# A fused language-model tower: ScalarE's split and TensorE's steps moved in the combine, and the drain moved in the dispatch

### What does this kernel compute?

```python
logits = (jnp.einsum('tzd,ed->tze', x, phi_w) + phi_b).reshape(t, z, n, p)
D = jax.nn.softmax(logits, axis=3)
C = jax.nn.softmax(logits, axis=2)
X_tilde = jnp.einsum('tznp,tzd->npd', D, x)
...
Y = jnp.einsum('tznp,npH->tzH', C, Y_tilde)
```

### What was edited?

In the dispatch, VectorE drains a bank after the shift of the step and one step earlier in its order. In the combine, VectorE multiplies 19 steps behind, not 18; ScalarE copies the high part 21 steps behind, not 18; TensorE takes its products 23 behind, not 22, and goes through its steps in twos: two transposes, two subtractions, then two products. The sums and the reciprocal of a chunk stand one step later. No instruction is added or removed.

```diff
--- before.py
+++ after.py
@@ -1446,12 +1446,12 @@
                 if n > 0:
                     low(n - 1)
             low(MP - 1)
-            for k in range(NS + LAG + 1):
-                done = k - LAG - 1
+            for k in range(NS + LAG):
+                if k < NS:
+                    shift(k)
+                done = k - LAG
                 if done >= 0 and done % MP == MP - 1:
                     drain(done // MP)
-                if k < NS:
-                    shift(k)
                 if 1 <= k <= NS:
                     total(k - 1)
                 if chain_at(k, LOW) is not None:
@@ -1615,7 +1615,7 @@
     JQ = QS // P
     NB = NK // JQ
     EXPS, WEIGHTS, LOADS = 22, 4, 3
-    DIVIDE, LAG = 18, 22
+    DIVIDE, SPLIT, LAG = 19, 21, 23
     with ExitStack() as ctx:
         s = Scope(ctx, nc, "comb")
         sb = s.sb
@@ -1703,17 +1703,20 @@
                     mm.then_inc(S["ymm"], 1)
 
             maxima(0)
-            for k in range(NK + LAG):
+            for k in range(0, NK + LAG + 1, 2):
                 c, j = k // ST, k % ST
                 if k < NK:
                     turn(k)
+                    turn(k + 1)
                     lower(k)
-                if j == 1 and 1 <= c <= NC:
+                    lower(k + 1)
+                if j == 2 and 1 <= c <= NC:
                     sums(c - 1)
                 if j == 8 and c + 1 < NC:
                     maxima(c + 1)
-                if k >= LAG:
-                    combine(k - LAG)
+                for m in (k - LAG, k + 1 - LAG):
+                    if 0 <= m < NK:
+                        combine(m)
 
         @block.scalar
         def _(act):
@@ -1729,7 +1732,7 @@
                 wait(act, S["sps"], c)
                 act.copy(tot[:], p_s[c % 3][:]).then_inc(S["tot"], 1)
 
-            for k in range(NK + DIVIDE):
+            for k in range(NK + SPLIT):
                 c, j = k // ST, k % ST
                 if k < NK:
                     act.wait_ge(S["lps"], k + 1)
@@ -1737,8 +1740,8 @@
                     act.activation(e[:, k % EXPS, :], p_l[k % 2][:], ACT.Exp).then_inc(S["e"], 1)
                 if j == 0 and 1 <= c <= NC:
                     total(c - 1)
-                if k >= DIVIDE:
-                    weights_high(k - DIVIDE)
+                if k >= SPLIT:
+                    weights_high(k - SPLIT)
 
         @block.gpsimd
         def _(pool):
```

### Where does the old version spend its time?

How to read it: one execution, slowest core, us unless ns; L and a number is a source line. 1 busy time by engine, 2 the same in 40 slices (tenths; PEclk the granted TensorE clock), 3 DMA queues, 4 the chain that set the end, 5 groups by cost and what they waited for, 6 DMA issues and landing times. The chain is left out here.

```text
span 3173.5 us, 47958 instructions
## 1 busy us (share of the span) xinstructions
PE 2678.7 (84%) x14830; PEld 2098.4 (66%) x14830; DVE 2255.8 (71%) x4853; ACT 1197.0 (38%) x2339; POOL 1527.0 (48%) x1757
## 2 busy tenths in 40 slices
PE   0888887888858999992899999999985888888888
PEld 0566665666648999992556555655552788877888
DVE  6677777777756565653899999998865655565555
ACT  0444444454523333331333333333321444444443
POOL 0465555565642222212666666666540344444445
PEclk9777878787868999996899999999995999999999
DMA  8000000000003222212222222233228432333331
GB/s 224 4 27 22 19 13 11 11 13 8 5 29 100 79 74 96 77 41 59 88 100 100 98 98 103 100 98 96 91 91 253 136 107 100 110 105 106 115 105 40
DMA packets 169014, 250.25 MB, mean 79 GB/s; under 512 B 33812, under 2 KB 83506, under 8 KB 168282
## 3 DMA queue, kind: packets, MB, share of 16 engines
q1 hardware_dynamic: 142904, 201.62, 19.3%
q0 software_dynamic: 15488, 35.49, 3.8%
q10 hardware_dynamic: 10402, 10.49, 1.0%
HBM read 140.77 MB, written 115.34 MB: 81 GB/s over the span
## 5 line engine op out<-in xcount | busy, mean ns | idle before, releaser
L1748 POOL TENSOR_TENSOR comb_c_lo<-comb_cc,comb_c_hi 128x512 fp32r<-128x512 f32 x256 | 328.3, 1284 | 394.5 <-ACT comb_c_hi L1725 384.3
L1278 PE MATMUL disp_a<-disp_w,disp_xn 128*128 128x512 f32 x1024 | 465.9, 596 | 20.9 <-DVE slots_acc L1441 16.2
L1701 PE MATMUL comb_y<-all_hi,comb_c_hi 128*128 128x256 f32 x1024 | 311.4, 304 | 39.0 <-DVE all_res L1797 39.0
L1315 ACT ACTIVATE disp_w<-disp_w 128x1024 f32<-128x1024 f32 x128 | 135.6, 1060 | 549.0 <-DVE disp_w L1418 549.0
L1278 PEld LDWEIGHTS disp_a<-disp_w,disp_xn 128*128 128x128 f32 x1024 | 193.3, 190 | 222.5 <-issue 175.8
L1776 DVE TENSOR_TENSOR comb_s<-comb_s,comb_e 128x512 f32<-128x512 f32 x224 | 156.6, 699 | 242.3 <-ACT comb_e L1737 241.3
L1725 ACT CAST comb_c_hi<-comb_cc 128x512 fp32r<-128x512 f32 x256 | 158.7, 620 | 397.6 <-DVE comb_cc L1791 369.5
L1701 PE MATMUL comb_y<-all_lo,comb_c_hi 128*128 128x256 f32 x1024 | 299.0, 292 | 0.0
L1701 PE MATMUL comb_y<-all_hi,comb_c_lo 128*128 128x256 f32 x1024 | 298.4, 291 | 0.0
L1346 POOL TENSOR_TENSOR disp_halves<-disp_w 128x512 f32<-128x512 f32 x128 | 165.5, 1293 | 215.6 <-ACT disp_w L1315 215.0
L1351 POOL TENSOR_TENSOR disp_w<-disp_w,disp_ru 128x1024 f32<-128x1024 f32 x128 | 250.0, 1953 | 5.4 <-DVE disp_ru L1429 5.4
(11 more groups left out here) (270 smaller groups left out, 7598.3 us busy)
## 6 DMA issues: line engine op xcount, KB each, us to landing
scratch_logits<-disp_lb SPq DMA_DIRECT2D x128, 512.0 KB, 2.7
comb_lt<-scratch_logits SPq DMA_DIRECT2D x64, 1024.0 KB, 5.1
moe_raw<-L_attn_W SPq DMA_DIRECT2D x16, 1024.0 KB, 6.9
sexp_ew<-L_ffn_expert_w SPq DMA_DIRECT2D x64, 256.0 KB, 3.6
scratch_dispatched<-att_zero ACTq DMA_DIRECT2D x10, 1024.0 KB
moe_xrow<-scratch_dispatched SPq DMA_DIRECT2D x40, 256.0 KB, 4.6
scratch_expert_rows<-moe_y POOLq DMA_DIRECT2D x40, 256.0 KB, 3.1
out<-all_res SPq DMA_DIRECT2D x16, 512.0 KB, 6.9
```

The source lines that it names most:

```text
L1278: mm = pe.matmul(p_a[bank % 3][:], xn[:, g % 2, 2 * m + a, h * (P + 1):h * (P + 1) + P], w[:, k % RING, a * QS:(a + 1) * QS], start=m == 0 ...
L1315: act.activation(w[:, k % RING], w[:, k % RING], ACT.Exp).then_inc(S["e"], 1)
L1701: mm = pe.matmul(p_y[bank % 3][:, a * D:(a + 1) * D], lhs[:, k % WEIGHTS, cs], rhs[:, j, :], start=j == 0 and a == 0 and n == 0, stop=j == ...
L1748: pool.tensor_tensor(c_lo[:, k % WEIGHTS, :], cc[:, k % WEIGHTS, :], c_hi[:, k % WEIGHTS, :].bitcast(F32), ALU.subtract).then_inc(S["clo"], 1)
```

### How fast was the old version?

| what | value |
|---|---|
| median of 3 runs | 3180.02 us (3172.04 to 3180.82) |
| profiled execution | 3175.2 us, span 3173.5 us |
| busy: PE / DVE / POOL / ACT | 2678.7 / 2255.8 / 1527.0 / 1197.0 us |
| dispatch, about 1520 to 2370 us | PE busy 96.3 of 100 us in its middle |
| combine, 2450 to 3173.5 us | 44.4 us from one chunk's sums to the next's |
| longest wait of ACT's high part (L1725) for DVE's product (L1791) in the combine | 5.3 us |
| one reciprocal on DVE (L1784) | 3.35 us |

### What did the forecast say?

With the loop through ScalarE opened, TensorE should bound the combine. 3180 less 118 us there and 6 in the dispatch gave 3056, said as 3060 us, range 3030 to 3120.

### Faster or slower?

The kernel now needs 4.7% less time.

The changed kernel takes 3032.99 us (median of 4 runs, 3028.6 to 3035.97) against 3180.42 us for the kernel before, a ratio of 0.9534 (95% interval 0.9503 to 0.9565). That is 147 us less, inside the range and further down than the 3060 us forecast.

A forecast was written before the change was run, and what follows sets the result against it.

The forecast's parts named there:

- TensorE is busiest but does not set the pace: Combine: TensorE has most work, yet chunk periods take 44.4 us against its 35.3 at full clock.
- The loop through ScalarE: Combine: exponential, VectorE's addition and multiplication, then high part ahead of the next exponential; exponentials follow by 2.47 us.
- The reciprocal in the same loop: Combine: the reciprocal sits in the loop through ScalarE and keeps ScalarE from its exponentials for 5.3 us.
- The gain of a chunk, 7.9 us: Combine: a chunk falls to 36.5 us, so 15 x 7.9 = 118 us come off.
- TensorE's own 35.3: Combine: TensorE's full-clock work a chunk, 16 steps of 2.11 us, 1.12 of sums and 0.44 of maxima.
- Half clock as a part of the loss: Combine: the other 9 us of a chunk are idle time and half clock, made by the loop and reciprocal.
- The drain in the dispatch, 6 us: Dispatch: the earlier drain can return at most the 16.2 us TensorE waits there; 6 us counted.
- The twos hide ScalarE's work: Combine: 2.88 us of products in a pair hide two exponentials and two high parts of about 0.6 each.
- The rival way: Combine: twos starve TensorE, half clock for 8 of 16 steps, chunk about 53 us, near 3300 us; slower 0.04.
- The sum: Whole kernel: 3180 - 118 - 6 = 3056 us, said as 3060 since some wait closes at the chunk's edge.

### Why was the prediction right in kind and short in size?

**Main cause, shown.** The kernel got 147 us faster (3180.4 to 3033.0 us). By the traces about 137 of them are the combine's, and they came because ScalarE's copy of the high part (the product rounded for TensorE, with GpSimd making the remainder) no longer stands right behind VectorE's multiplication of the same step. About 11 are the dispatch's, from the earlier drain, which alone took 13 to 25 us off the times. The copy's old place closed a loop: exponential, addition, multiplication, high part, next exponential. A lap took 2.47 us, while TensorE needs 2.11 us a step at full clock. With only that copy moved two steps back, the kernel before took 3039.4 us, a ratio of 0.9558 (0.9528 to 0.9587), and the period of a chunk fell from 44.2 to 34.8 us. With the copy and the multiplication at one and the same step again, and TensorE's steps in twos, the later sums and the drain as changed, it took 3163.5 us (ratio 0.9944), and the period stayed at 43.7 us. In the kernel before, ScalarE's copy waited 363.8 us for VectorE's product over fifteen periods; in the changed kernel 2.6 us.

**TensorE is busiest but does not set the pace: right.** It had matmuls in 575.4 of 662.9 us and was still led. The Trainium skill, in "Perfetto Trace Analysis", section "Identifying the Most-Contended Engine", warns that TensorE's matmul busy share is no good measure of how near it is to its limit, and says to work first on the most contended engine. The trace agrees with the warning: 87% busy hid 9 us a chunk. The advice fits if it is read as TensorE's waits: the edit that paid touched none of TensorE's instructions, only the order of the engines that it waited for.

**The loop through ScalarE: right.** Exponentials could have started earlier by TensorE's work: over fifteen periods they waited for it 7.5 us in all. They stood in ScalarE's order behind a copy that waited for VectorE. The Trainium skill, in "PSUM — Partial Sum Buffer", section "Engine vs sequencer instructions", calls the queues of ScalarE, VectorE and GpSimd "strict FIFO"; the trace agrees, with an exponential issued just after each copy that had waited 1.35 us.

**The reciprocal in the same loop: right.** In the kernel before, two exponentials lay 6.43 us apart across it (2826.34 to 2832.77 us), not 2.47. In the run with the loop closed in twos its lap took 5.72 us, and the two instructions for the next chunk's maxima made another lap 3.9 us. The maxima's place in the loop was not foreseen. In that run the start of an addition and of the same one a chunk later lie 43.9 us apart (2820.89 to 2864.79 us). Exponentials waited for TensorE for only 2.4 us in fifteen periods, so almost nothing of the period was TensorE's.

**The gain of a chunk, 7.9 us: too small.** This is the term that was mis-sized: it measured (662.9 - 525.6) / 15 = 9.2 us, so 137 us instead of 118. The forecast kept 1.2 us over TensorE's own 35.3, half a microsecond at the drain and the rest for half clock. The drain's wait is 0.2 us a chunk, the granted clock is 1.00, and the sums take 0.86 us, not the 1.12 read from one chunk before. TensorE's bare work of a period is 8 x 4.21 + 0.86 + 0.44 = 35.0 us. The sums of neighbouring chunks lie 35.4 to 35.5 us apart; the rest is the 0.2 us at the drain and the six products behind it, which took 0.98 us instead of 0.72. That the average over the fifteen is 35.0 as well is chance: the first took 32.3 us and the last 32.5, because they carry less work.

**Half clock as a part of the loss: hardly a cause.** The forecast put the 9 us of a chunk down to idle time and half clock, and named the loop as what makes them. In the kernel before, TensorE's sums took 2.08 us at some chunks (at 2559.23 and 2603.67 us) and 1.12 at others (at 2825.98 and 2870.47 us). The distance from one chunk's sums to the next's was nearly the same, 44.44 and 44.49 us, at a granted clock of 0.92 and 0.96. At one place a chunk the clock did reach the loop:

```profile
2842.74 1.65 PE comb_y L1701 x6
2844.39 0.85 PE comb_l L1678 x4
2845.24 0.44 PE comb_l L1685
2845.68 0.02 issue
2845.71 0.61 ACT comb_e L1737
```

Behind its wait for the drain TensorE needed 1.65, 0.85 and 0.44 us for what takes 0.72, 0.44 and 0.24 at full clock, and the next exponential came 3.07 us after the one before, not 2.47. That is 0.6 us a chunk at most. It is about what the run with the loop closed in twos was shorter by: a granted clock of 0.98 instead of 0.93, and 43.9 us between neighbouring sums instead of 44.4 to 44.5. For the rest TensorE ran slower in time that it would else have waited. To book half clock as a loss of its own would have counted that time twice.

**The drain in the dispatch, 6 us: too small.** Alone it gave a ratio of 0.994 (0.992 to 0.996), 3160.7 us. That is 18 us by the medians (13 to 25 by the interval). In the trace the dispatch ends 11.1 us earlier in the changed kernel. TensorE's wait for the drain fell from 16.2 to 2.1 us; 4.2 us of that came back as a longer wait for the copy of the logits. The forecast counted 6 us of a wait that was nearly all to be had.

**The twos hide ScalarE's work: true and of no use.** With TensorE's combine back in single steps the changed kernel took 3028.1 us (ratio 0.9529, 0.9502 to 0.9556), with periods of 34.9 us on average. The rival way, that pairs would starve TensorE and halve its clock, did not come: ScalarE's exponentials held TensorE up once in fifteen periods, for 0.5 us. From the first exponential to the last sums the twos took 545.1 us in the trace and single steps 540.7: 2.3 us of the difference fall before the first sums, where no products fill the pairs (19.5 against 17.2 us), and neighbouring sums lie 35.4 to 35.5 us apart in twos and 35.0 to 35.1 in single steps. So the twos cost about 4 us by one trace of each; the times, about 5 us apart, lie within the runs' spread and do not show it. The twos alone in the kernel before were not tried.

**The sum.** 118 and 6 were forecast and the time said was 3060 us; 137 and 11 were there by the trace, and with 0.9 us in the tail and 4.3 lost ahead of the first sums they are the 145 us between the spans.

### What carries over to other kernels?

Follow the order of work on each engine round in a circle. Where engine A waits for B's result of a step and then starts the work that B's next step needs, the time of one lap sets the pace, even if both engines are under 60% busy and a third one is near 90%; a lag of two steps at one link opened it here, with the buffers that were there already. What lay inside the closed lap was paid almost in full (the 3.36 us reciprocal made its lap 3.25 us longer, the two instructions for the maxima 1.43), while the 1.28 us drain, ahead of a wait of 1.18 us, cost nothing. And the low clock of an engine that was led by others was hardly a loss to add to its idle time.

### What did the runs show of the hardware beyond what was expected?

The granted clock of TensorE was 0.93 in the kernel before, with single steps, and 0.98 in the run with the loop closed in twos, though it had matmuls in 575.4 of 662.9 us in the one and in 562.9 of 655.5 us in the other, 87% and 86%. The waits lay otherwise: in the kernel before, 39.0 us of them were 14 waits for the drain of up to 2.8 us and 33.4 us were waits for ScalarE's copy of the sums; in twos there were none of either, but 74 for GpSimd (45.6 us) and 28 for the exponential (45.1 us). The two kernels also differ in their lags; no run shows which of this the clock went by.

GpSimd's subtraction (L1748 before, L1751 after) has a mean of 1284 ns before and 1318 ns after; two of it in a row took 2.98 us in one place where others take 2.55, at a time when VectorE and ScalarE were both busy; no run shows why. It cost next to nothing here: over fifteen periods TensorE waited for it once, for 3.5 us, where the products begin.
